# Forming the weighted expert rows on GpSimd instead of VectorE in a one-core decoder layer

## The chip, the cores and the metric
The kernel runs on one core of one Trainium2 chip. The metric is device time in microseconds of one execution; the time of a kernel is the median of its runs. All stretches and lines below are of one profiled execution of that core.

## The reference
One decoder layer on x of shape (4, 2048, 512), fp32 throughout: causal self-attention with one head and a position bias, then cross-attention of 16 heads over a context of 154 rows, then a mixture of experts; each part is added to its input and normalised over the 512 columns. The part that the change touches is the mixture of 8 experts with 32 inner columns each:

```python
s = _ln(r, g_r, b_r) + sigmoid(alpha) * _ln(c, g_c, b_c)     # one score per row and expert
topv, sel = jax.lax.top_k(s, 2)
w = jax.nn.softmax(topv, axis=-1)                            # weights of the two best
for e in range(8):
    h = silu(Vf @ W1[e].T + b1[e])                           # 32 columns
    out = h @ W2[e].T + b2[e]
    delta = delta + out * where(sel == e, w, 0).sum(-1)[:, None]
```

The kernel scales the 32 columns of each expert's `h` by that expert's weight ahead of the product with `W2`, so that the sum over experts is one product over 256 columns.

## The kernel before
The first half of the kernel (`attention_part`, to about 1316 us) is the self-attention. The second half (`post_part`) is the rest of the layer, and the change lies in it. It works on groups of 512 rows (`T` = 4 tiles of 128 rows), 16 groups in all. Four stages are overlapped: Q (queries and first scores) of group g, A (cross-attention) of group g-1, M (output projection, normalisation, gate) of group g-2 and F (experts and last normalisation) of group g-3. A loop of 13 passes (kind `QAMF`) holds all four; `Q`, `QAW` and `QAM` fill the pipeline, `AMF`, `MF` and `F` drain it. F, and so the step in question, runs 16 times: 13 in the loop and once in each of `AMF`, `MF` and `F`.

The order of the work is written out by hand in the strings `SCHEDULE`, `FILL` and `LAST` at the head of `post_part`. Each engine walks the same list and issues only what is its own, in that order, so a wait of an engine holds back everything behind it in the list on that engine. In the loop the step `weigh` stands in this row:

```
pT.1.0 pT.1.1 wo.2 norm.2 res.1 weigh pT.1.2 x2.0 scores.3 wa.2 wo.3 x2.1 exps.3.0 inv.0 pv.0 wa.3 exps.3.1 om.0 oT.0
```

The steps that the prediction speaks of:
- `weigh` (`weigh_hidden`, VectorE): from the ranks and exponentials of the scores it forms the weights (L1438 to L1441), halves them (`half_w`, L1443), puts their high and low parts beside the experts' rows in `hid` (L1444 to L1446), and multiplies the 4 x 256 columns of `hid` by `half_w`, each weight over 32 columns (L1448). That last one signals `hid_ready`.
- `hT.t` (TensorE L1113): waits for `hid_ready` and transposes the three chunks of tile t of `hid`; ScalarE (L1232) and VectorE (L1327) take the high and low parts; `yw.t` multiplies them by `W2`.
- `norm.n` (VectorE L1357, GpSimd L1040 and L1046): reciprocal row sums, a packed copy of the ends of the probabilities, and the widened reciprocals.
- `scores.n`: TensorE L1143; then VectorE adds the mask and takes row maxima in 8 pieces (L1348) and forms `shift` (L1351), which the exponentials (`exps`, ScalarE L1265) wait for.
- `wo.t` (TensorE): a product into one of two PSUM banks (`mmp`). `wa.t` (VectorE L1370, L1372, L1375): adds the residual, which frees the bank, and takes the moments; GpSimd L1071 to L1080 goes on from them.
- `inv.c` (TensorE L1167), then `pv.c` (L1178, L1180): the product with the values, into the bank that `wa.2` freed for c = 0.
- `oT.c` (GpSimd L1051), `ys.t` (VectorE L1455, L1457; GpSimd L1056, L1059), `y.t` (VectorE L1337, then a DMA out of GpSimd, L1064), `moments` (VectorE L1392 to L1400, then GpSimd L1084), `ranks` (VectorE L1407 to L1424).

Small dependent VectorE instructions are joined by `Chain.link`: each signals one semaphore and the next waits for it.

Of the kernel before, what the change touches and what calls it, by code (L numbers as in the profile page):

```python
# [27 lines left out]
P = 128  # L28
# [7 lines left out]
E, INNER, PV = 8, 32, 8  # L36
# [11 lines left out]
ALU = mybir.AluOpType  # L48
# [650 lines left out]
def post_part(nc, ident, ready, turned, wg_d, w2_d, x1_d, kT_d, vm_d, vr_d, mask_d, bg_d, alpha_d, gain_d, shift_d, out_d):  # L699
    T = 4  # L700
# [100 lines left out]
    with ExitStack() as scope:  # L801
# [3 lines left out]
        def sem(name):  # L805
            return scope.enter_context(nc.semaphore("p_" + name))
# [113 lines left out]
        silu_ready = sem("silu_ready")  # L920
        s_rel_ready = sem("s_rel_ready")
        s_exp_ready = sem("s_exp_ready")
        hid_ready = sem("hid_ready")
        y_full = sem("y_full")
        y_in = sem("y_in")
# [85 lines left out]
        @block.gpsimd  # L1011
        def _(pool):
            pool.memset(before[:], 1.0).then_inc(constants, 1)
            pool.memset(hid[:], 0.0).then_inc(constants, 1)
            pool.memset(minus_half[:], -0.5).then_inc(constants, 1)
            pool.memset(plus_half[:], 0.5).then_inc(constants, 1)
            pool.memset(probs_end[0][:], 0.0).then_inc(constants, 1)
            pool.memset(probs_end[1][:], 0.0).then_inc(constants, 1)
            pool.memset(eps[:], EPS).then_inc(constants, 1)
            pool.memset(minus_one[:], -1.0).then_inc(constants, 1)  # L1020
            pool.memset(ones[:], 1.0).then_inc(constants, 1)
            pool.wait_ge(constants, 9)
            pool.affine_select(out=before[:], in_=before[:], compare_op=ALU.is_gt, fill=0.0, base=0,
                               pattern=[[1, E], [-1, E]], channel_multiplier=0).then_inc(constants, 1)
            for at in (E * INNER + 16, E * INNER + 40):
                pool.memset(hid[:, :, at:at + 1], 1.0).then_inc(constants, 1)
            pool.wait_ge(constants, 12)
            pool.wait_ge(ready[2].loaded, 16)
            for c in range(C):
                square_part = ready[2].whole[:, c, c * P:(c + 1) * P]  # L1030
                pool.tensor_tensor(square_part, square_part, ident[:], ALU.add).then_inc(identity_added, 1)

            def body(kind, q, a, m, f, i):
                for what, *at in PLANS[kind]:
                    t = at[0] if at else 0
                    if what == "norm":
                        g = q if t == 0 else a
                        k = t % 2
                        pool.wait_ge(exp_done, g * (EXPS * NH) + EXPS * (t + 1))
                        pool.tensor_tensor(probs_end[k][:, :, 0:CREM], probs[k][:, :, P:CTX],  # L1040
                                           ones[:].unsqueeze(2).broadcast_to([P, HALF, CREM]),
                                           ALU.mult).then_inc(probs_ready, 1)
                        pool.wait_ge(inv_ready, g * NH + t + 1)
                        wide = [P, 2, 4, Q]
                        sums = inv_sum[:, t % 4, :].rearrange("p (t r) -> p t r", t=2)
                        pool.tensor_tensor(inv_wide[:, t % 4], sums.unsqueeze(3).broadcast_to(wide),  # L1046
                                           ones[:].unsqueeze(2).unsqueeze(3).broadcast_to(wide), ALU.mult) \
                            .then_inc(inv_spread, 1)
                    elif what == "oT":
                        pool.wait_ge(oT_hi_ready, a * C + t + 1)  # L1050
                        pool.tensor_tensor(oT[1][:, t, :], attended[:], oT[0][:, t, :].bitcast(F32), ALU.subtract) \  # L1051
                            .then_inc(oT_ready, 1)
                    elif what == "ys":
                        pool.wait_ge(mo_y_ready, f * T + t + 1)
                        k = t % 2
                        pool.tensor_tensor(spread_y[:, k:k + 1], mo_y[:, k, 1:2], eps[:], ALU.add) \  # L1056
                            .then_inc(spread_y_ready, 1)
                        pool.wait_ge(spread_y_ready, f * T + t + 1)
                        pool.tensor_tensor(rstd_y[:, k:k + 1], spread_y[:, k:k + 1], minus_half[:, 0:1],  # L1059
                                           ALU.pow).then_inc(rstd_y_ready, 1)  # L1060
                    elif what == "y":
                        pool.wait_ge(y_ready, f * T + t + 1)
                        pool.sem_inc(passed, 1)
                        pool.dma_start(out_d[bass.ds(f * T + t, 1)].rearrange("a p n -> p (a n)"),  # L1064
                                       y[t % 2][:]).then_inc(stored[t % 2], 16)
                    elif what == "ga":
                        pool.wait_ge(norm2_ready, m * T + t + 1)
                        pool.tensor_tensor(norm[:, t, :], norm2[:, t, :], plus_half[:], ALU.pow).then_inc(norm_ready, 1)
                    elif what == "wa":
                        pool.wait_ge(mo_a_ready, m * T + t + 1)  # L1070
                        pool.tensor_tensor(spread_a[:, t:t + 1], mo_a[:, t, 1:2], eps[:], ALU.add) \  # L1071
                            .then_inc(spread_a_ready, 1)
                        pool.wait_ge(spread_a_ready, m * T + t + 1)
                        pool.tensor_tensor(rstd_a[:, t:t + 1], spread_a[:, t:t + 1], minus_half[:, 0:1], ALU.pow) \
                            .then_inc(rstd_a_ready, 1)
                        pool.tensor_tensor(minus_mean[:, t:t + 1], mo_a[:, t, 0:1], minus_one[:], ALU.mult) \
                            .then_inc(minus_mean_ready, 1)
                        pool.wait_ge(rstd_a_ready, m * T + t + 1)
                        pool.wait_ge(minus_mean_ready, m * T + t + 1)
                        pool.tensor_tensor(offset_a[:, t:t + 1], minus_mean[:, t:t + 1], rstd_a[:, t:t + 1], ALU.mult) \  # L1080
                            .then_inc(offset_a_ready, 1)
                    elif what == "moments":
                        pool.wait_ge(spread_g_ready, m + 1)
                        pool.tensor_tensor(rstd_g[:], spread_g[:], minus_half[:], ALU.pow).then_inc(rstd_g_ready, 1)  # L1084

            for k, free in enumerate(stored):
                pool.dma_start(unused[:, k:k + 1], alpha_d.broadcast_to([P, 1])).then_inc(free, 16)
            iterations(pool, body)
            for k in range(2):
                pool.wait_ge(stored[k], 16 * G * T // 2 + 16)  # L1090
# [220 lines left out]
        def _(dve):  # L1311
            def body(kind, q, a, m, f, i):
# [6 lines left out]
                        dve.tensor_scalar(t[:, 1, :], t[:, 1, :], alpha[:, 0:1], None, ALU.mult).then_inc(tables, 1)  # L1319
                    dve.wait_ge(tables, 3)  # L1320
                chain_m = Chain(dve, chain_m_sem, T + 7)
                chain_f = Chain(dve, chain_f_sem, 10 + 8 + T)

                def low(out, hi, chunks, what, at):
                    k, _ = use("tr", kind, i, what, at)
# [106 lines left out]
                def weigh_hidden():  # L1432

                    dve.wait_ge(s_exp_ready, f + 1)
                    dve.wait_ge(silu_ready, f + 1)
                    w = weight[:]
                    w_hi, w_lo, w_hi_again = (hid[:, :, E * INNER + at:E * INNER + at + E] for at in (0, E, 32))
                    chain_f.link(dve.scalar_tensor_tensor(rank[:], rank[:], 1.5, s_exp[:], ALU.is_lt, ALU.mult), f)  # L1438
                    chain_f.link(dve.tensor_reduce(den[:], rank[:], X, ALU.add), f)
                    chain_f.link(dve.reciprocal(den[:], den[:]), f)  # L1440
                    chain_f.link(dve.tensor_tensor(w, rank[:], den[:].unsqueeze(2).broadcast_to([P, T, E]),  # L1441
                                                   ALU.mult), f)
                    chain_f.link(dve.tensor_scalar(half_w[:], w, 0.5, None, ALU.mult), f)  # L1443
                    chain_f.link(dve.tensor_copy(w_hi.bitcast(F32R), w), f)  # L1444
                    chain_f.link(dve.tensor_tensor(w_lo, w, w_hi, ALU.subtract), f)
                    chain_f.link(dve.tensor_copy(w_hi_again, w_hi), f)  # L1446
                    h = hid[:, :, 0:E * INNER]
                    dve.tensor_tensor(  # L1448
                        h.rearrange("p t (e j) -> p t e j", e=E), h.rearrange("p t (e j) -> p t e j", e=E),
                        half_w[:].unsqueeze(3).broadcast_to([P, T, E, INNER]), ALU.mult).then_inc(hid_ready, 1)  # L1450

                def mixture_moments(t):
                    dve.wait_ge(y_in, f * T + t + 1)
# [124 lines left out]
```

## Time and profile before

| | us |
|---|---|
| median of 3 runs | 2688.20 |
| lowest and highest | 2686.73, 2690.17 |
| the profiled execution | 2685.95 |
| its span in the profile | 2684.4 |

| engine | busy us | share of the span |
|---|---|---|
| TensorE (PE) | 2531.6 | 94% |
| VectorE (DVE) | 1384.4 | 52% |
| ScalarE (ACT) | 1227.7 | 46% |
| GpSimd (POOL) | 774.8 | 29% |

The 1.55 us between the profiled execution's time and its span lie around the traced instructions. Busy time is not a measure of peak work; queueing instructions are not counted. In the rows below, "idle before" or a bracket at the end of a line is the idle time of that engine just before the instruction, with what ended it. Bracketed releasers are inferred from semaphores. In the timeline a line begins with start and duration in us. The duration that the profile gives an instruction of VectorE includes the time in which it was issued and couldn't yet run.

### The profile page before, as it was taken

What the parts mean: (1) busy time and instruction counts of PE and PEld (TensorE: products, weight loads), DVE (VectorE), ACT (ScalarE), POOL (GpSimd) and SP (SyncE); (2) the same over time, 40 slices, a digit from 0 to 9 for tenths busy, and PEclk for the clock granted to TensorE, in tenths of its full rate; (3) what the DMA queues carried; (4) which work ended last, traced back from release to release, by engine and by line L of the source; (5) the groups of instructions that cost most, each with busy time, mean ns of one, the idle gap of its engine ahead of it and who ended that gap; (6) DMA issues with size and microseconds to landing.
All of it is one profiled execution on the core that took longest, in us unless ns stands there. A gap on an engine that the chain in (4) does not pass through costs nothing.

```text
span 2684.4 us, 46675 instructions
## 1 busy us (share of the span) xinstructions
PE 2531.6 (94%) x14248; PEld 1999.7 (74%) x14248; DVE 1384.4 (52%) x4767; ACT 1227.7 (46%) x3555; POOL 774.8 (29%) x1272
## 2 busy tenths in 40 slices
PE   8999999999999999999779999999999999999997
PEld 4778878888888888788546777777777777777776
DVE  1444345444444345443345666666666656666655
ACT  1322223222232223222377666666666666666652
POOL 2112111211122112121224333444334443334443
PEclk9999999999999999999879999999999999999999
DMA  3321122211222113211612222112222122222101
GB/s 144 106 83 61 48 78 91 63 55 56 76 91 63 48 56 106 67 60 35 181 36 62 70 63 73 57 50 65 73 63 73 40 67 69 63 73 61 49 25 40
DMA packets 129304, 183.81 MB, mean 68 GB/s; under 512 B 11490, under 2 KB 80227, under 8 KB 129124
## 3 DMA queue, kind: packets, MB, share of 16 engines
q1 hardware_dynamic: 102308, 93.80, 13.6%
q0 software_dynamic: 26816, 87.94, 9.9%
q8 instruction: 72, 1.18, 0.2%
q14 instruction: 108, 0.88, 0.1%
HBM read 110.56 MB, written 71.14 MB: 68 GB/s over the span
## 4 chain that ended last, share of the span: by engine, by line
PE 27%; DVE 11%; ACT 7%; issue 5%; POOL 1%; DVEq 0%; ACTq 0%; DMA 0%; POOLq 0%
PE p_mmp L56 5%; PE p_mmp L58 5%; PE p_mmp L57 5%; DVE post_probs L1348 4%; ACT post_probs L1265 4%; PE p_trp L1156 2%; PE p_mmp L1180 2%; PE p_mmp L1178 2%; PE p_trp L1113 2%; PE p_scores L1143 1%; DVE post_x L1370 1%; ACT post_qT L1281 1%; ACT post_hT_hi L1232 1%; DVE post_stats L1372 1%; PE p_trp L1160 1%
## 5 line engine op out<-in xcount | busy, mean ns | idle before, releaser
L1265 ACT ACTIVATE post_probs<-post_probs,post_shift 128x154 f32<-128x154 f32 x1024 | 418.4, 412 | 148.3 <-DVE post_shift L1351 142.5
L580 ACT ACTIVATE attn_pT_hi<-a_trp 128x512 fp32r<-128x512 f32 (+3 forms) x160 | 84.9, 531 | 529.6 <-PE a_trp L507 529.6
L1348 DVE CUSTOM_DVE_ANT_0 post_probs<-p_scores,post_mask_row 128x154 f32<-128x154 f32 x1024 | 254.4, 313 | 65.5 <-PE p_scores L1143 58.6
L56 PE MATMUL scores<-attn_xT_hi,attn_qT_lo 128*128 128x512 f32 (+3 forms) x640 | 230.8, 361 | 8.3 <-issue 4.9
L58 PE MATMUL scores<-attn_xT_hi,attn_qT_hi 128*128 128x512 f32 (+3 forms) x640 | 231.2, 361 | 0.0
L57 PE MATMUL scores<-attn_xT_lo,attn_qT_hi 128*128 128x512 f32 (+3 forms) x640 | 230.8, 361 | 0.0
L56 PE MATMUL a_mmp<-attn_v_hi,attn_pT_lo 128*128 128x512 f32 x544 | 223.1, 410 | 2.2 <-DVE attn_pT_lo L651 2.2
L58 PE MATMUL a_mmp<-attn_v_hi,attn_pT_hi 128*128 128x512 f32 x544 | 214.0, 393 | 0.0
L57 PE MATMUL a_mmp<-attn_v_lo,attn_pT_hi 128*128 128x512 f32 x544 | 212.9, 391 | 0.0
L659 DVE CUSTOM_DVE_ANT_0 attn_probs<-scores,attn_alibi 128x512 f32<-128x512 f32 (+3 forms) x160 | 97.8, 611 | 195.1 <-PE scores L58 189.6
L1265 ACT ACTIVATION_READ_ACCUMULATOR post_probs<-post_probs,post_shift 128x1 f32 x1024 | 192.8, 188 | 0.0
L426 POOL DMA_DIRECT2D x<-attn_res x64 | 37.7, 588 | 457.4 <-DVE attn_res L681 428.4
L1156 PEld LDWEIGHTS p_trp<-ident,post_probs 128*128 128x128 f32 x1024 | 121.0, 142 | 51.0 <-issue 40.4
L421 POOL TENSOR_TENSOR attn_spread<-attn_moments,attn_eps 128x1 f32<-128x1 f32 x64 | 23.1, 361 | 462.3 <-DVE attn_moments L676 462.3
L651 DVE TENSOR_TENSOR attn_pT_lo<-a_trp,attn_pT_hi 128x512 fp32r<-128x512 f32 (+3 forms) x160 | 96.8, 606 | 105.2 <-ACT attn_pT_hi L580 103.5
L1156 PE MATMUL p_trp<-ident,post_probs 128*128 128x128 f32 x1024 | 137.5, 275 | 7.4 <-DVE post_x2T_lo L1327 6.8
L56 PEld LDWEIGHTS scores<-attn_xT_hi,attn_qT_lo 128*128 128x128 f32 x640 | 121.9, 190 | 26.7 <-issue 9.3
L1251 ACT ACTIVATE post_pT<-p_trp 128x512 f32<-128x512 f32 x256 | 135.5, 579 | 5.0 <-PE p_trp L1156 4.9
L57 PEld LDWEIGHTS scores<-attn_xT_lo,attn_qT_hi 128*128 128x128 f32 x640 | 122.0, 191 | 17.4
L58 PEld LDWEIGHTS scores<-attn_xT_hi,attn_qT_hi 128*128 128x128 f32 x640 | 122.1, 191 | 15.6
L563 ACT ACTIVATE attn_v_hi<-a_mmp 128x512 fp32r<-128x512 f32 x64 | 38.2, 597 | 195.6 <-PE a_mmp L58 192.8
L639 DVE TENSOR_TENSOR attn_v_lo<-a_mmp,attn_v_hi 128x512 fp32r<-128x512 f32 x64 | 44.2, 691 | 159.7 <-ACT attn_v_hi L563 159.7
(247 smaller groups left out, 6570.1 us busy)
## 6 DMA issues: line engine op xcount, KB each, us to landing
attn_x_in<-xT_tiles_in SPq DMA_DIRECT2D x64, 256.0 KB, 3.1
attn_res<-x_rows_in POOLq DMA_DIRECT2D x64, 256.0 KB, 3.2
x<-attn_res POOLq DMA_DIRECT2D x64, 256.0 KB, 2.4
x1T_hi<-attn_x1T_hi POOLq DMA_DIRECT2D x64, 256.0 KB, 2.9
x1T_lo<-attn_x1T_lo POOLq DMA_DIRECT2D x64, 256.0 KB, 3.3
post_x1T_hi<-x1T_hi SPq DMA_DIRECT2D x64, 256.0 KB, 5.0
post_x1T_lo<-x1T_lo SPq DMA_DIRECT2D x64, 256.0 KB, 7.2
post_x_res<-x SPq DMA_DIRECT2D x64, 256.0 KB, 2.6
```

Source lines behind the costliest of these rows:

```text
L56: pe.matmul(out, ll, rh, start=start, stop=False, skip_group_check=skip)
L57: pe.matmul(out, lh, rl, start=False, stop=False, skip_group_check=skip)
L58: return pe.matmul(out, lh, rh, start=False, stop=stop, skip_group_check=skip)
L580: act.activation(pT[m % 2][0][:, 0:w], trp[bank_of("tr", kind, key)][:, 0:w], ACT.Copy) \
L651: dve.tensor_tensor(pT_lo[:, 0:w], trp[k][:, 0:w], pT_hi[:, 0:w].bitcast(F32), ALU.subtract).then_inc(tr_free[k], 1)
L659: dve.tensor_tensor_reduce(probs[i % 2][:, start:start + w], scores[k][:, 0:w], bias[:, at:at + w], 1.0, CUT, ALU.add, ALU.max, chunk_max[ ...
L1113: last = pe.transpose(out[:, c * P:(c + 1) * P], src[:, c * P:(c + 1) * P], ident[:])
L1156: last = pe.transpose(out[:, r * P:(r + 1) * P], probs[at % 2][:, 4 * k + r, 0:P], ident[:])
L1178: pe.matmul(out[r * DH:(r + 1) * DH, :], vm[:, h * DH:(h + 1) * DH], pT[:, r, :], start=True, stop=False, skip_group_check=True)
L1251: act.activation(pT[:, 0:4, t * P:(t + 1) * P], trp[k][:].rearrange("p (r n) -> p r n", r=4), ACT.Copy).then_inc(tr_free[k], 1)
L1265: act.activation(head, head, ACT.Exp, bias=shift[:, at % 2, j:j + 1], scale=float(DH) ** -0.5, accum_out=row_sum[:, at % 2, j:j + 1]).then ...
L1348: dve.tensor_tensor_reduce(probs[n % 2][:, j, :], scores[:, j % 4, at:at + CTX], mask_row[:], 1.0, CUT, ALU.add, ALU.max, row_max[:, j:j + ...
```

## The change
The product at L1448 goes from VectorE to GpSimd. The copy at L1446 ends the VectorE part of the step and signals a new semaphore, `weights_ready`; it is no longer a link of the chain, whose count falls by one. GpSimd gets a branch for the step `weigh` in its walk over the list: it waits for `silu_ready` and `weights_ready`, forms the product in place, and signals `hid_ready`. The place of `weigh` in the list stays, so on GpSimd the product stands behind `norm.2` and ahead of `wa.2` in the loop.

```diff
+        weights_ready = sem("weights_ready")
...
+                    elif what == "weigh":
+                        pool.wait_ge(silu_ready, f + 1)
+                        pool.wait_ge(weights_ready, f + 1)
+                        h = hid[:, :, 0:E * INNER].rearrange("p t (e j) -> p t e j", e=E)
+                        pool.tensor_tensor(h, h, half_w[:].unsqueeze(3).broadcast_to([P, T, E, INNER]),
+                                           ALU.mult).then_inc(hid_ready, 1)
...
-                chain_f = Chain(dve, chain_f_sem, 10 + 8 + T)
+                chain_f = Chain(dve, chain_f_sem, 10 + 7 + T)
...
-                    chain_f.link(dve.tensor_copy(w_hi_again, w_hi), f)
-                    h = hid[:, :, 0:E * INNER]
-                    dve.tensor_tensor(
-                        h.rearrange("p t (e j) -> p t e j", e=E), h.rearrange("p t (e j) -> p t e j", e=E),
-                        half_w[:].unsqueeze(3).broadcast_to([P, T, E, INNER]), ALU.mult).then_inc(hid_ready, 1)
+                    dve.tensor_copy(w_hi_again, w_hi).then_inc(weights_ready, 1)
```

## Rows read from the trace of the kernel before

**Rows 1.** The page: busy time of each engine, share of the span, instructions.
```profile
PE 2531.6 (94%) x14248; PEld 1999.7 (74%) x14248; DVE 1384.4 (52%) x4767; ACT 1227.7 (46%) x3555; POOL 774.8 (29%) x1272
```

**Rows 2.** Busy us in a stretch of one loop pass: then PE clock, DMA share, GB/s.
```profile
1976.00:2058.00 82.00, 77.94 (x513) 59.19 (x514) 51.08 (x222) 54.61 (x183) 32.70 (x55) 1.00 0.25 63
```

**Rows 3.** Waits of TensorE, 1450 to 2684 us: us in total, times, longest.
```profile
PE p_mmp L1178 <- DVE post_x L1370: 23.8, 14, 1.8
...
PE p_trp L1113 <- DVE post_hid L1448: 3.8, 1, 3.8
```

**Rows 4.** Timeline of VectorE around the product in one loop pass.
```profile
1976.19 0.43 DVE L1446 COPY post_hid<-post_hid 128x32 f32<-128x32 f32 x1
1976.65 1.58 DVE L1448 TENSOR_TENSOR post_hid<-post_hid,post_half_w 128x1024 f32<-128x1024 f32 x1
1978.16 0.30 DVE L1348 CUSTOM_DVE_ANT_0 post_probs<-p_scores,post_mask_row 128x154 f32<-128x154 f32 x1
...
1980.17 0.17 DVE L1351 TENSOR_SCALAR post_shift<-post_row_max 128x8 f32<-128x8 f32 x1
1980.36 0.69 DVE L1370 TENSOR_TENSOR post_x<-p_mmp,post_x_res 128x512 f32<-128x512 f32 x1
```

**Rows 5.** Timeline of TensorE in the same pass.
```profile
1978.75 0.60 PE L1167 MATMUL p_trp<-ident,post_inv_wide 128*128 128x128 f32 x4
1981.11 1.07 PE L1178 MATMUL p_mmp<-post_pT,post_vm 128*32 128x512 f32 x8 [1.76 <-DVE post_x L1370]
...
1986.92 0.49 PE L1113 MATMUL p_trp<-ident,post_hid 128*128 128x128 f32 x3
```

**Rows 6.** Timeline of GpSimd in the same pass.
```profile
1976.05 0.54 POOL L1040 TENSOR_TENSOR post_probs_end<-post_probs,post_ones 128x208 f32<-128x208 f32 x1
1976.54 0.61 POOL L1046 TENSOR_TENSOR post_inv_wide<-post_inv_sum,post_ones 128x256 f32<-128x256 f32 x1
...
1982.20 0.19 POOL L1071 TENSOR_TENSOR post_spread_a<-post_mo_a,post_eps 128x1 f32<-128x1 f32 x1 [5.04 <-DVE post_mo_a L1375]
```

**Rows 7.** GpSimd's groups by form: busy us, mean ns, idle before.
```profile
L1051 POOL TENSOR_TENSOR post_oT_lo<-post_attended,post_oT_hi 128x512 fp32r<-128x512 f32 x64 | 82.2, 1284 | 121.9 <-ACT post_oT_hi L1270 120.2
L1046 POOL TENSOR_TENSOR post_inv_wide<-post_inv_sum,post_ones 128x256 f32<-128x256 f32 x128 | 77.8, 608 | 26.4 <-DVE post_inv_sum L1357 26.4
L1040 POOL TENSOR_TENSOR post_probs_end<-post_probs,post_ones 128x208 f32<-128x208 f32 x128 | 68.1, 532 | 150.5 <-ACT post_probs L1265 150.5
...
L1031 POOL TENSOR_TENSOR post_wv<-post_wv,ident 128x128 f32<-128x128 f32 x4 | 1.7, 452 | 0.1
```

**Rows 8.** Timelines of GpSimd and VectorE around 2608 us.
```profile
2608.09 1.29 POOL L1051 TENSOR_TENSOR post_oT_lo<-post_attended,post_oT_hi 128x512 fp32r<-128x512 f32 x1 [1.64 <-ACT post_oT_hi L1270]
...
2608.13 1.28 DVE L1395 TENSOR_SCALAR post_mean<-post_mean 128x8 f32<-128x8 f32 x1
```

**Rows 9.** All instances of three VectorE lines: duration ns min/median/max.
```profile
L1348 DVE CUSTOM_DVE_ANT_0 post_probs<-p_scores,post_mask_row x1024: 303/314/322, 1323.5 to 2590.8; 128x154 f32<-128x154 f32 x171
...
L1395 DVE TENSOR_SCALAR post_mean<-post_mean x16: 170/171/1285, 1467.4 to 2647.1; 128x8 f32<-128x8 f32 x16
...
L1448 DVE TENSOR_TENSOR post_hid<-post_hid,post_half_w x16: 1224/1580/1582, 1484.9 to 2660.2; 128x1024 f32<-128x1024 f32 x16
```

**Rows 10.** Timelines of VectorE and TensorE in the pass AMF.
```profile
2548.75 1.23 DVE L1448 TENSOR_TENSOR post_hid<-post_hid,post_half_w 128x1024 f32<-128x1024 f32 x1
...
2551.90 0.17 DVE L1351 TENSOR_SCALAR post_shift<-post_row_max 128x8 f32<-128x8 f32 x1
...
2552.82 0.64 PE L1178 MATMUL p_mmp<-post_pT,post_vm 128*32 128x512 f32 x4 [0.89 <-DVE post_x L1370]
```

**Rows 11.** Timelines of VectorE and GpSimd in the last pass, F.
```profile
2660.23 1.22 DVE L1448 TENSOR_TENSOR post_hid<-post_hid,post_half_w 128x1024 f32<-128x1024 f32 x1
...
2668.08 0.18 DVE L1457 BATCH_NORM_AGGREGATE post_mo_y<-post_stats 128x2 f32<-128x6 f32 x1 [0.15 <-DVE post_stats L1455]
...
2668.36 0.18 POOL L1056 TENSOR_TENSOR post_spread_y<-post_mo_y,post_eps 128x1 f32<-128x1 f32 x1 [12.23 <-DVE post_mo_y L1457]
```

## The prediction, made before the changed kernel ran

> **What bounds the kernel now.** I read the page first: TensorE is busy for 94% of the span, VectorE for 52%, GpSimd for 29% [rows 1]. A busy VectorE instruction taken away is therefore worth nothing by itself; it counts where TensorE waits for what stands behind it. Second, the stretch of one pass of the loop: TensorE is busy for 77.94 of 82.00 us at full clock, so some 4.1 us of a pass are idle [rows 2]. Third, TensorE's waits over the second half. The largest is `pv.0` (L1178) waiting for VectorE's `wa.2` (L1370): 23.8 us in 14 waits, none over 1.8 [rows 3]. Fourteen is 13 passes of the loop and AMF. For the product itself TensorE waits once only, 3.8 us [rows 3]; that is the last pass, F.
>
> Fourth, the timelines of one pass around that wait. On VectorE the product starts at 1976.65 and is recorded with 1.58 us, the mask additions of `scores.3` begin at 1978.16, `shift` at 1980.17, and `wa.2` runs from 1980.36 to 1981.05 [rows 4]. TensorE has finished `inv.0` at 1979.35 and starts `pv.0` at 1981.11, after 1.76 us of idling [rows 5]. So the product stands in front of the very instruction that TensorE waits for, in every pass. Once VectorE starts `scores.3` sooner, `wa.2` and `pv.0` come sooner; up to about 1.7 us a pass can be had before `inv.0` becomes the limit.
>
> **What is removed.** Without the product, VectorE is free for `scores.3` at 1976.65 instead of 1978.16: 1.51 us [rows 4]. Taken alone this would put `shift` at 1980.17 - 1.51 = 1978.66. Of the recorded 1.58 us, 0.36 are no work: the shortest instance takes 1.22 [rows 9]. So this one really ran from 1976.65 + 0.36 = 1977.01. GpSimd's L1046 is recorded until 1976.54 + 0.61 = 1977.15 [rows 6], so VectorE got going 0.14 us before GpSimd's recorded end.
>
> **What is added, and the price of the product on GpSimd.** No row has this product on GpSimd, so I bound its duration, d. Its two nearest relatives are products with an operand repeated over the columns: 208 columns take 532 ns and 256 take 608 [rows 7]. The line through both gives 608 + 768 x 76/48 ns = 1.82 us for 1024 columns; with the 0.19 us of a one-column instruction [rows 6] as fixed part, 0.19 + 1024 x (0.608 - 0.19)/256 = 1.86 us. The other pair has two full operands: 128 columns in 452 ns and 512 in 1284 [rows 7], which gives 1284 + 512 x 832/384 ns = 2.39 us. I take 1.85, since the new instruction is a multiplication, has one full operand and one repeated over 32 columns, and so is nearest to L1040; 1.82 and 2.4 stay as the ends.
>
> The Trainium skill (GPSIMD Engine Reference, section "Elementwise — side-by-side cycle accounting") speaks against the change: it puts a two-operand elementwise instruction on GpSimd at some 2.6 cycles per column whatever the operands, 4497 ns for 2048 columns against 2293 on VectorE, and concludes that elementwise work belongs on VectorE. My estimate from that page is half of 4497 ns, 2.25 us, and the gain would be nearer 12 us than the sum below. The rows of the full operands agree with the page; those of the repeated ones are cheaper than it says.
>
> **When it starts, and the new wait.** GpSimd comes to the product behind `norm.2`. L1046 ends at 1977.15. It began itself at 1976.54, 0.05 us before the recorded end of L1040 in front of it, so the product starts at about 1977.10; the weights are ready at 1976.62 [rows 4, 6], so GpSimd doesn't wait for them. It ends at 1978.95. Behind it on GpSimd stands `wa.2`'s L1071, which sat idle 5.04 us until 1982.20 [rows 6] and has room. Who needs the result is `hT.0` at 1986.92 [rows 5], some 1.4 us sooner after the change: still over 6 us later. So a product slower than VectorE's costs nothing there.
>
> But while GpSimd runs a wide instruction, some of VectorE's are held. At 2608.13 a `tensor_scalar` of 8 columns, L1395, took 1.28 us against a median of 171 ns, beside L1051 of GpSimd, which ran until 2609.38; it really ran from 2608.13 + 1.28 - 0.17 = 2609.24, again 0.14 before GpSimd's recorded end [rows 8, 9]. `shift` (L1351) is the same form of instruction. The mask additions are not held: of 1024, none took over 322 ns [rows 9]. So of what VectorE now does beside the product only `shift` is caught. It can run from 1977.10 + 1.85 - 0.14 = 1978.81 instead of 1978.66. The gain per pass is 1980.17 - 1978.81 = **1.36 us**; in general 3.21 - d, at most 1.51. It lies within the 1.76 us of TensorE's wait, of which about 0.4 stays.
>
> **The sum.** Loop: 13 x 1.36 = 17.7 us less. AMF: here the product took 1.23, VectorE comes to `shift` about 1.14 us sooner, at 2550.76. GpSimd's product, started at about 2548.75, lets go at 2548.75 + 1.85 - 0.14 = 2550.46, so nothing is held; TensorE's wait is 0.89 [rows 10] and nearly all of it goes: 0.85 less. MF: TensorE waits for the product in F alone [rows 3], and no scores stand behind it in MF; I take nothing, though VectorE is rid of some 1.2 us there. F: nothing covers the product. It ran from 2660.23 to 2661.45. A handover from VectorE to GpSimd takes 2668.36 - 2668.26 = 0.10 us [rows 11], so GpSimd starts at about 2660.30 and ends at 2662.15: 0.7 more. The semaphore count and the changed link cost nothing that I can see; the same instruction ends the chain. Total: 17.7 + 0.85 - 0.7 = **17.8 us less**. The profiled execution took 2685.95 (span 2684.4 and 1.55 around it) and would take 2668.1; it lay 2.25 under the median of 2688.2, so against the median I forecast **2670.4**.
>
> A measurement of this kernel can tell some 0.2%, 5.4 us, from no change.
>
> **Rivals.**
> 1. *The product takes as long as with two full operands*, d = 2.4. For it: the pair L1031 and L1051 [rows 7], and that the repeated operand here changes every 32 columns, while L1040's is one value. `shift` is then held until 1979.36, a pass gains 0.81, the loop 10.5, AMF 0.85, and F loses 1.25: 10.1 less, 2678.1. Chance 0.20.
> 2. *TensorE meets another wait sooner and gives the gain back.* Of the 4.1 us of idle time in a pass, 2.3 are elsewhere [rows 2, 3], behind ScalarE's and VectorE's copies out of PSUM. Those follow TensorE's own transposes and so move with it, which speaks against. If all is lost, F alone is left: 2688.9; if half, about 2680. Chance 0.12, of which 0.05 for half or more kept.
> 3. *Slower.* One mechanism: the product keeps VectorE's `shift` back for longer than the product on VectorE did. By the terms above the balance 13 x (3.21 - d) + (3.29 - d) - (d - 1.15) is zero at d = 3.08 us, and beyond that every pass lengthens the wait of `pv.0`. It would need GpSimd to be slowed by VectorE's traffic, or to pay for each run of 32 columns. With twice my price, d = 3.7, it is 15 x 0.62 = 9.3 more, 2697.5. Against it: no group of GpSimd's wide rows comes near 3 ns a column [rows 7]. Chance 0.08.
>
> If `shift` isn't held at all, a pass gains 1.51 and the total is 19.8, 2668.4; I count this to the forecast, whose chance is 0.60. Its own range is 2668 to 2674.
>
> **How the numbers follow.** The range has to reach from the unheld `shift` (2668.4, with 1 us for the measurement) over the second price (2678.1) to half a gain (2680): 2667.5 to 2680.5 holds 0.60 + 0.20 + some 0.03. Faster by over 0.2%: 0.60 + 0.20 + 0.05 = 0.85. Within 0.2%: the rest of rival 2, 0.07. Slower: 0.08.
>
> **What would show each step.** The group of L1448 is gone from VectorE, and one of 16 with 128x1024 stands on GpSimd at 1.8 to 1.9 us. `scores.3` begins right behind the copy L1446. `shift` of that step is recorded with some 0.3 us, where 0.17 was the rule; 0.8 would mean rival 1, over 1.7 rival 3. TensorE's wait L1178 for L1370 falls from 23.8 to about 5 us in all, with the other waits unchanged; if they grow, rival 2 holds. The wait of `hT.0` in F rises from 3.8 to 4.5. I am wrong if the wait at `pv.0` stays above 1 us a pass, or if it goes and the span doesn't follow.

## The result, and the profile after

| | before | after |
|---|---|---|
| median us | 2688.15 (4 runs) | 2666.8 (4 runs) |
| lowest to highest | 2686.73 to 2690.17 | 2665.55 to 2670.14 |
| profiled execution, its span | 2685.95, 2684.4 | 2667.76, 2666.3 |

The ratio after to before is 0.9919, with a 95% interval of 0.9906 to 0.9931: the change saves 21.4 us, 0.8%. The interval reaches from 18.5 to 25.3 us less. The forecast was 17.8 less, 2670.4, with a range that began at 2667.5. The direction and the place were right and the gain was larger than the range allowed. The two profiled executions differ by 18.2 us only. That the medians give 3 us more is part of what had to be explained.

Lines behind L923 of the kernel before have moved: by one as far as GpSimd's branch for `weigh`, where the product is now L1071, and by seven behind it, so that `shift` is L1358, `wa` L1377, `inv` L1174 and `pv` L1185. The page's engine line, answering to [rows 1]:

```profile
PE 2526.7 (95%) x14248; PEld 1996.6 (75%) x14248; DVE 1362.1 (51%) x4751; ACT 1227.8 (46%) x3555; POOL 805.0 (30%) x1288
```

GpSimd has 16 instructions and 30 us more, VectorE 16 fewer and 22 us less. TensorE's waits from 1450 us on, against [rows 3] (in total, times, longest):

```profile
PE p_trp L1120 <- POOL post_hid L1071: 4.6, 1, 4.6
PE p_mmp L1185 <- DVE post_x L1377: 4.6, 13, 0.4
PE p_mmp L56 <- DVE post_x L1377: 4.2, 8, 0.8
```

The wait of `pv.0` (L1185) has gone from 23.8 us to 4.6. The wait of the last pass for `hid` rose from 3.8 to 4.6. The third line is the product `wo.2`, which waits for `wa.0` to free its bank. One pass, the timelines of GpSimd, VectorE and TensorE, against [rows 4 to 6]:

```profile
2047.21 0.54 POOL L1041 TENSOR_TENSOR post_probs_end<-post_probs,post_ones 128x208 f32<-128x208 f32 x1
2047.70 0.61 POOL L1047 TENSOR_TENSOR post_inv_wide<-post_inv_sum,post_ones 128x256 f32<-128x256 f32 x1
2048.28 1.92 POOL L1071 TENSOR_TENSOR post_hid<-post_hid,post_half_w 128x1024 f32<-128x1024 f32 x1
2051.95 0.19 POOL L1078 TENSOR_TENSOR post_spread_a<-post_mo_a,post_eps 128x1 f32<-128x1 f32 x1 [1.76 <-DVE post_mo_a L1382]
```
```profile
2047.35 0.43 DVE L1453 COPY post_hid<-post_hid 128x32 f32<-128x32 f32 x1
2047.70 0.31 DVE L1355 CUSTOM_DVE_ANT_0 post_probs<-p_scores,post_mask_row 128x154 f32<-128x154 f32 x1
...
2049.72 0.50 DVE L1358 TENSOR_SCALAR post_shift<-post_row_max 128x8 f32<-128x8 f32 x1
2050.14 0.68 DVE L1377 TENSOR_TENSOR post_x<-p_mmp,post_x_res 128x512 f32<-128x512 f32 x1
```
```profile
2049.91 0.60 PE L1174 MATMUL p_trp<-ident,post_inv_wide 128*128 128x128 f32 x4
2050.87 1.07 PE L1185 MATMUL p_mmp<-post_pT,post_vm 128*32 128x512 f32 x8 [0.36 <-DVE post_x L1377]
```

The mask additions (L1355) begin at 2047.70, beside the end of the copy, where 1.5 us of product used to lie between. The product stands on GpSimd from 2048.28 to 2050.20. `shift` is recorded with 0.50 us where it takes 0.17 alone: it got going at 2049.72 + 0.50 - 0.17 = 2050.05, 0.15 before GpSimd's recorded end. The same holds in all 13 passes; here are all instances of the two lines (duration in ns, min/median/max), and those of the copy that ends VectorE's part of the step:

```profile
L1071 POOL TENSOR_TENSOR post_hid<-post_hid,post_half_w x16: 1900/1917/1921, 1483.8 to 2641.5; 128x1024 f32<-128x1024 f32 x16
```
```profile
L1358 DVE TENSOR_SCALAR post_shift<-post_row_max x128: 170/172/501, 1323.9 to 2572.4; 128x8 f32<-128x8 f32 x128
```
```profile
L1453 DVE COPY post_hid<-post_hid x16: 180/430/526, 1482.9 to 2641.2; 128x32 f32<-128x32 f32 x16
```

The copy is held too. It takes 0.18 us alone and is recorded with 0.43 in every pass of the loop, beside GpSimd's L1041; in the lines above it got going at 2047.35 + 0.25 = 2047.60, 0.15 before the recorded end of L1041. The kernel before has the same (181 and 429 ns), so the prediction lost nothing by leaving it out; but the step still pays 0.25 us a pass in both kernels for a hold that no run here took away.

**The passes are not alike.** The first VectorE instruction of a pass is the reciprocal of `norm.1`. The idle time before it, from the last VectorE work of the pass before, is put down to "issue": the engine goes round the loop. I call it the turn. Two reciprocals of the changed kernel, and TensorE behind the second:

```profile
2035.30 0.20 DVE L1364 RECIPROCAL post_inv_sum<-post_row_sum 128x8 f32<-128x8 f32 x1 [3.11 <-issue]
...
2116.24 0.20 DVE L1364 RECIPROCAL post_inv_sum<-post_row_sum 128x8 f32<-128x8 f32 x1 [3.66 <-issue]
...
2123.68 0.51 PE L56 MATMUL p_mmp<-post_wo_hi,post_oT_lo 128*128 128x512 f32 x1 [0.63 <-DVE post_x L1377]
```

After the longer turn everything behind it on VectorE is late, and `wo.2` waits 0.63 us for `wa.0`. Measured from the end of the copy in `weigh` to the next one, passes with a turn of 3.11 to 3.13 last 80.38 to 80.47 us; the pass with 3.66 lasts 80.95. In the first profile of the kernel before, 11 of 12 turns are 3.11 to 3.15 us, and those passes last 81.92 on average; the pass with 3.33 lasts 82.17.

### The profile page after: what moved, and what is told of

It reads as the page before. It is cut to its first block, busy times and chain, and to the rows that moved or that the text cites. A ratio compares the mean times of both kernels' runs of the same rounds, so it can differ in the third digit from the quotient of the medians.

```text
span 2666.3 us, 46678 instructions
## 1 busy us (share of the span) xinstructions
PE 2526.7 (95%) x14248; PEld 1996.6 (75%) x14248; DVE 1362.1 (51%) x4751; ACT 1227.8 (46%) x3555; POOL 805.0 (30%) x1288
## 4 chain that ended last, share of the span: by engine, by line
PE 31%; ACT 8%; DVE 7%; issue 4%; POOL 1%; DVEq 0%; ACTq 0%; DMA 0%; POOLq 0%
PE p_mmp L56 6%; PE p_mmp L58 6%; PE p_mmp L57 6%; ACT post_probs L1272 5%; DVE post_probs L1355 3%; PE p_trp L1163 3%; PE p_mmp L1187 2%; PE p_mmp L1185 2%; PE p_scores L1150 2%; PE p_trp L1120 2%; ACT post_qT L1288 1%; PE p_trp L1167 1%; ACT post_hT_hi L1239 1%; PE p_trp L1174 1%; ACT post_pT L1258 1%
## 5 line engine op out<-in xcount | busy, mean ns | idle before, releaser
L1355 DVE CUSTOM_DVE_ANT_0 post_probs<-p_scores,post_mask_row 128x154 f32<-128x154 f32 x1024 | 253.5, 314 | 65.7 <-PE p_scores L1150 58.9
L426 POOL DMA_DIRECT2D x<-attn_res x64 | 37.7, 588 | 457.7 <-DVE attn_res L681 428.7
```

The source lines that it names most:

```text
L1355: dve.tensor_tensor_reduce(probs[n % 2][:, j, :], scores[:, j % 4, at:at + CTX], mask_row[:], 1.0, CUT, ALU.add, ALU.max, row_max[:, j:j + ...
```

## The experiments

The experiments ran on three chips, each beside the kernel before. Its median was 2692.14 us on the first chip (seven runs), 2689.2 on the second (19) and 2689.93 on the third (13). So I give each run's difference to the kernel before and its interval, and lengths of passes of its profiled execution. The changed kernel ran beside the experiments on the second chip only, 22.0 us below the kernel before there. The runs without a product, with two products, with the product behind `wa.3` and with later loads are from the first chip; what they gain or lose against the changed kernel is read from their passes.

### No product at all

```diff
-                    elif what == "weigh":
-                        pool.wait_ge(silu_ready, f + 1)
-                        pool.wait_ge(weights_ready, f + 1)
-                        h = hid[:, :, 0:E * INNER].rearrange("p t (e j) -> p t e j", e=E)
-                        pool.tensor_tensor(h, h, half_w[:]...).then_inc(hid_ready, 1)
...
-                    dve.tensor_copy(w_hi_again, w_hi).then_inc(weights_ready, 1)
+                    dve.tensor_copy(w_hi_again, w_hi).then_inc(hid_ready, 1)
```

> Leaves out the product of the experts' rows with the halved weights on both engines (hid is used unscaled); the copy L1446 signals hid_ready. Theory (the gain is VectorE's time ahead of shift, less what GpSimd holds of shift): shift is recorded with 0.17 us in every pass, TensorE's wait of pv.0 for wa.2 falls to under 0.1 us a pass, so it is 0.33 us a pass (4.3 us in the loop) and 1.9 us in F better than the changed kernel: about 2660 to 2661. Rival (GpSimd's product costs nothing in the loop, the 0.35 us left at pv.0 has another cause): only F gains, about 2665.

Measured: 2664.14 us, 28.0 less than before, ratio 0.9890 (0.9873 to 0.9906). `shift` takes 0.17 and `wa.2` follows:

```profile
2049.53 0.17 DVE L1352 TENSOR_SCALAR post_shift<-post_row_max 128x8 f32<-128x8 f32 x1
2049.72 0.69 DVE L1371 TENSOR_TENSOR post_x<-p_mmp,post_x_res 128x512 f32<-128x512 f32 x1
```

The wait of `pv.0` is 0.15 us, not under 0.1, and passes with a turn of 3.12 last 80.21 to 80.24, 0.2 less than in the changed kernel and not 0.33. In F the transposes wait 2.5 us for `hid`, where the changed kernel's wait 4.6. The rival (only F gains) is out: every pass is shorter. The order of effects is the theory's, the size of the hold was overrated: of the 0.33 us that `shift` is held, 0.2 reach TensorE. The absolute forecast (2660 to 2661) was too low on this chip.

### Two products on GpSimd

```diff
+                        pool.tensor_tensor(h, h, ones[:].unsqueeze(2).unsqueeze(3).broadcast_to([P, T, E, INNER]),
+                                           ALU.mult).then_inc(once, 1)
+                        pool.wait_ge(once, f + 1)
                         pool.tensor_tensor(h, h, half_w[:]...
```

> GpSimd first multiplies the same 1024 columns by one, waits for that, and then forms the product: twice 1.92 us. Theory (VectorE's shift is held only while one wide GpSimd instruction runs, and gets its turn between two): in the loop shift arrives 1.45 us after the first begins, is let go at 1.78 as in the changed kernel, and the loop keeps its length; AMF and F lose some 2 us each: about 2671. Rival (GpSimd's occupancy as such sets the pass, or no turn is had between the two): shift waits for both, each pass is 2 us longer, about 2697.

Measured: 2671.68 us, 20.5 less than before, ratio 0.9922 (0.9905 to 0.9938). The rival had put it at 2697, the theory at about 2671. GpSimd's timeline and VectorE's in one pass:

```profile
2047.07 1.90 POOL L1072 TENSOR_TENSOR post_hid<-post_hid,post_ones 128x1024 f32<-128x1024 f32 x1
2049.05 1.91 POOL L1075 TENSOR_TENSOR post_hid<-post_hid,post_half_w 128x1024 f32<-128x1024 f32 x1
2050.92 0.19 POOL L1082 TENSOR_TENSOR post_spread_a<-post_mo_a,post_eps 128x1 f32<-128x1 f32 x1
```
```profile
2048.51 0.48 DVE L1362 TENSOR_SCALAR post_shift<-post_row_max 128x8 f32<-128x8 f32 x1
2048.91 0.68 DVE L1381 TENSOR_TENSOR post_x<-p_mmp,post_x_res 128x512 f32<-128x512 f32 x1
```

`shift` gets its turn between the two, and the loop keeps its length: 80.43 us with a turn of 3.13. In AMF, where `shift` comes 2.2 us behind the copy and meets the second instruction, it is recorded with 1.83 us and `pv.0` waits 1.45. The transposes of F wait 6.6 us. So GpSimd can work twice as long on the product for nothing in the loop, as long as `shift` meets an early end.

### The same product, begun later

```diff
+                        first = h[:, 0:2]
+                        pool.tensor_tensor(first, first, ones[:].unsqueeze(2).unsqueeze(3).broadcast_to([P, 2, E, INNER]),
+                                           ALU.mult).then_inc(once, 1)
+                        pool.wait_ge(once, f + 1)
                         pool.tensor_tensor(h, h, half_w[:]...
```

> GpSimd first multiplies two tiles (512 columns) by one and waits for that; the product then begins some 1.1 us later and, at 1.92 us, still runs long after VectorE has come to shift. Theory: shift is let go only 0.14 us before the product's end, so it is recorded with 1.5 to 1.7 us, the wait at pv.0 is 1.4 to 1.6 us and each pass is 1.1 us longer than in the changed kernel: 13 x 1.1 + 1.1 in F, and up to 0.5 in AMF: 15 to 16 us slower, although GpSimd works less than in the run with two products of 1024. Rival (the total of GpSimd's work decides): less slow than that run, by half.

Measured: 2684.57 us (10 runs), against 2667.17 for the changed kernel on the same chip: 17.4 slower (15 to 16 were expected), with less work on GpSimd than the run above.

```profile
1973.92 1.04 POOL L1073 TENSOR_TENSOR post_hid<-post_hid,post_ones 128x512 f32<-128x512 f32 x1
1975.04 1.91 POOL L1076 TENSOR_TENSOR post_hid<-post_hid,post_half_w 128x1024 f32<-128x1024 f32 x1
```
```profile
1975.37 1.61 DVE L1363 TENSOR_SCALAR post_shift<-post_row_max 128x8 f32<-128x8 f32 x1
1976.89 0.68 DVE L1382 TENSOR_TENSOR post_x<-p_mmp,post_x_res 128x512 f32<-128x512 f32 x1
```
```profile
1977.62 1.07 PE L1190 MATMUL p_mmp<-post_pT,post_vm 128*32 128x512 f32 x8 [1.48 <-DVE post_x L1382]
```

`shift` arrives 0.33 us after the product has begun and really runs at 1975.37 + 1.61 - 0.17 = 1976.81, 0.14 before the product's end. A pass with a turn of 3.11 lasts 81.50, 1.1 more than in the changed kernel, as expected. The two runs show that neither GpSimd's load nor the arrival of `hid` sets the loop, but the end of whatever wide GpSimd instruction `shift` meets.

### The product behind wa.3

```diff
+            def weigh_rows(f):
+                pool.wait_ge(silu_ready, f + 1)
+                pool.wait_ge(weights_ready, f + 1)
+                h = hid[:, :, 0:E * INNER].rearrange("p t (e j) -> p t e j", e=E)
+                pool.tensor_tensor(h, h, half_w[:]...).then_inc(hid_ready, 1)
...
-                    elif what == "weigh":
+                    elif what == "weigh" and kind in APART:
+                        weigh_rows(f)
...
+                        if t == 3 and f is not None and kind not in APART:
+                            weigh_rows(f)
```

The last two lines stand at the end of GpSimd's branch for `wa`.

> On GpSimd the product stands behind the steps of wa.3 instead of ahead of wa.2, in the loop and AMF. Theory: it no longer runs beside shift, which is recorded with 0.17 us; the wait at pv.0 falls from 0.35 to under 0.1 us; hT.0 comes later still. 0.3 us a pass less than the changed kernel, about 2662. Rival (the hold matters nowhere, or the late product and its followers oT.0 and norm.3 become late): the same as the changed kernel or slower, 2667 or more.

Measured: 2665.95 us, where about 2662 was expected; 26.2 less than before, ratio 0.9901 (0.9885 to 0.9918).

```profile
2045.91 0.17 DVE L1363 TENSOR_SCALAR post_shift<-post_row_max 128x8 f32<-128x8 f32 x1
2046.11 0.69 DVE L1382 TENSOR_TENSOR post_x<-p_mmp,post_x_res 128x512 f32<-128x512 f32 x1
```

Passes with a turn of 3.13 last 80.22 to 80.25, as without any product: 0.2 less than with the product ahead of `wa.2`. `hT.0` now waits up to 0.2 us for the late product, in all 13 passes, and it costs nothing that the passes show. The wait at `pv.0` fell to 0.15 us and not under 0.1, and the gain is two thirds of the 0.3 us a pass that were expected. In the times it is 13 x 0.2 = 2.6 us, which this run's spread (2660.8 to 2666.5) can't separate; the profile alone shows it.

### The loads of the values later

```diff
-                    elif what == "values" and kind != "QAW":
-                        sp.wait_ge(out_ready, a * C)
-                        load_values(a)
...
+                        if at == 0 and a is not None:
+                            sp.wait_ge(out_ready, a * C)
+                            load_values(a)
```

The new lines stand behind the residual loads in SyncE's branch for `res`.

> The loads of the values (vm, vr; 512 KB) are issued behind the residual load of res.0 instead of as soon as om.3 of the pass before is done. In the changed kernel VectorE's first instruction of a pass (reciprocal of norm.1) begins 3.1 to 3.8 us after its last of the pass before, while these loads fill the DMA engines, and passes with 3.6 are 0.5 us longer than those with 3.1. Theory (the fetch of VectorE's code at the loop's turn queues behind these loads): the idle time falls well under 3.1 us and is the same in every pass, every pass lasts at most 80.4 us, about 2662 or less. Rival (the turn has its own length, whatever the DMA engines do): idle time and passes as before, 2667.

Measured: 2663.0 us, 29.1 less than before, ratio 0.9893 (0.9877 to 0.9910). Here are VectorE's 12 turns in the changed kernel, then in this one (total, count, longest):

```profile
DVE post_inv_sum L1364 <- issue: 41.1, 12, 3.8
```
```profile
DVE post_inv_sum L1364 <- issue: 37.6, 12, 3.4
```

The theory was half right. The turn has a length of its own, 3.10 to 3.12 us, which the loads don't cause: 12 x 3.11 = 37.3. Longer ones became rare: seven of 12 turns over 3.3 us in the changed kernel, one of 12 here. In the long turn shown above, which ended at 2116.24, the changed kernel issued the 512 KB of values at 2112.87 and 2113.29, and from 2113.8 to 2115.8 the DMA engines were busy for 0.83 of the time.

The traces say more, packet by packet. Inside every turn a packet of 8 KB runs on the queue that the profile calls instruction. Take the two profiles of the kernel before and the two of the changed kernel, and count from VectorE's last work before the turn. In the 25 turns of up to 3.15 us the packet has landed after 1.53 to 1.69 us; in the 20 turns over 3.3 us only after 2.01 to 2.39, since it either started late or took over 0.8 us instead of 0.33 to 0.48. So a long turn goes with a late instruction packet. The loads ran in all of those turns, the short ones too: they make a long turn possible and not certain. And the one turn of 3.38 us in the run here has no load in it and still a late start of its packet (1.50 instead of 1.2 us). That the packet waits behind the loads' packets in a DMA engine fits most of this and isn't shown.

The gain here is 7.1 us more than the changed kernel's own on the other chip. By the turns 3.5 of it are explained; for the rest there is no run of the changed kernel on this chip.

### The two kernels again, and the kernel before with late loads

> The kernel before, unchanged, for its passes in another execution. Its first profile had a turn of 3.11 to 3.15 us in 11 of 12 passes and lay 2.2 us under its median. Theory (the loads of the values can lengthen the turn in this kernel too, and the first profile was a quick execution): several passes over 82.0 us, each by what its turn is over 3.12. Rival (long turns came with the change): all passes at 81.9.

> The changed kernel, unchanged, on the same chip as the others of this call. Theory: passes of 80.4 us where the turn is 3.11, longer by the rest of the turn in others, and 21 to 26 us less than the kernel before on this chip; pv.0 waits 0.35 us in every pass.

> The kernel before (product on VectorE) with the loads of the values behind res.0. Theory (the loads lengthen some of VectorE's turns in either kernel, and this is apart from the change): turns of 3.11 to 3.2 us nearly everywhere, passes of 81.9 us, the wait of pv.0 stays at 1.76, some 2 to 6 us less than the kernel before. Rival (only the changed kernel gains from it): as the kernel before.

| | us, median | ratio to before | 12 turns, total, longest | passes |
|---|---|---|---|---|
| before again | 2687.91 | 0.9992 (0.9982 to 1.0001) | 40.8, 4.0 | 81.93 to 83.96 |
| after again | 2667.17 | 0.9920 (0.9903 to 0.9936) | 41.1, 4.0 | 80.41 to 81.31 |
| before, loads late | 2686.21 | 0.9982 (0.9973 to 0.9992) | 38.1, 3.4 | 81.91 to 82.23 |

The kernel before has the long turns too. Its first profile, on which the prediction rests, was one with hardly any, and its profiled execution here took 2692.94 us. Late loads help it as well, by 0.2%: the interval is just clear of one, while the same kernel against itself (before again) gave 0.9992. Passes with a turn of 3.11 or 3.12 last 81.93 to 81.95 before, one apart that is told of next, and 80.41 to 80.43 after: **1.52 us a pass** for the change by itself.

Two of the 12 passes of the second profile of before, 83.66 and 83.96 us, have another cause. The first of them in stretches of 2 us (busy time of each engine; the PE clock, DMA share and GB/s stand at the end), and TensorE's timeline:

```profile
2062.06:2064.06 2.00, 0.71 (x6) 0.38 (x4) 1.94 (x16) 0.25 (x1) 0.00 (x0) 1.00 0.00 0
2064.06:2066.06 2.00, 1.52 (x9) 0.47 (x10) 1.81 (x4) 2.00 (x10) 0.35 (x2) 0.93 0.00 0
2066.06:2068.06 2.00, 2.00 (x6) 1.07 (x5) 1.66 (x4) 1.59 (x8) 1.34 (x5) 0.50 0.47 131
2068.06:2070.06 2.00, 2.00 (x11) 1.83 (x10) 0.30 (x2) 1.61 (x3) 1.60 (x4) 0.72 0.74 195
```
```profile
2064.54 1.07 PE L1178 MATMUL p_mmp<-post_pT,post_vm 128*32 128x512 f32 x8 [1.78 <-DVE post_x L1370]
2065.54 1.89 PE L1180 MATMUL p_mmp<-post_pT,post_vr 128*128 128x512 f32 x2
```

Behind the 1.78 us of idling at `pv.0` the granted clock fell from 1.00 to 0.50, that is from 2.4 to 1.2 GHz, and came back some 3 us later. L1180 took 1.89 us where an ordinary pass has 1.13. Such a pass is 1.7 us longer than its neighbours. It happened in 2 of the 36 loop passes of the three profiles of kernels with the product on VectorE, and in none of the 96 of the eight others, of which seven idle 0.4 us or less at `pv.0`. That the removed wait also removes this risk fits, but the eighth, with the late product and 1.48 us of waiting, had none in its 12 either; it isn't shown.

### The three together

The product on GpSimd behind `wa.3`, the loads behind `res.0`, and in F alone the product on VectorE as before:

```diff
+                    if kind == "F":
+                        dve.wait_ge(weights_ready, f + 1)
+                        h = hid[:, :, 0:E * INNER].rearrange("p t (e j) -> p t e j", e=E)
+                        dve.tensor_tensor(h, h, half_w[:]...).then_inc(hid_ready, 1)
```

> The product behind wa.3 on GpSimd, the values' loads behind res.0, and in F alone the product on VectorE again. Theory, by the separate runs: passes of 80.2 us with turns of 3.11 nearly everywhere; shift at 0.17; the first transpose of F waits 3.8 us for hid as in the kernel before: 2658 on the chip of the earlier call, 6 to 8 us less than the changed kernel. Rival: the late product and the late loads meet, and hT.0 or pv.0 waits: no better than either alone.

Measured: 2659.15 us against 2667.17 for the changed kernel on the same chip, 8.0 less (6 to 8 were expected), and 0.9885 (0.9868 to 0.9901) of the kernel before: 30.1 us less. TensorE's waits:

```profile
PE p_trp L1125 <- DVE post_hid L1462: 3.8, 1, 3.8
...
PE p_trp L1125 <- POOL post_hid L1038: 2.4, 13, 0.2
PE p_mmp L1190 <- DVE post_x L1382: 1.4, 9, 0.2
PE p_mmp L56 <- DVE post_x L1382: 0.8, 4, 0.3
```

Passes last 80.14 to 80.44 us, the longest turn is 3.33. It is the best version of this study.

## Why the prediction was partly wrong

**What held.** The mechanism was right in each step. The product's removal frees VectorE ahead of `shift` and `wa.2`, and TensorE's wait at `pv.0` shrinks: forecast about 0.4 us left, measured 0.35. The product on GpSimd was put at 1.85 us and takes 1.92. It starts 0.49 us behind the end of the copy; forecast 0.48. `shift` is held in the loop alone and let go 0.14 to 0.15 us before GpSimd's recorded end, as forecast, though it is recorded with 0.50 us and not with 0.3. MF: nothing. From the copy in F to the span's end it is 24.9 us instead of 24.2: 0.7 more, as forecast. The stretch between the copies of AMF and MF is 1.0 shorter; forecast 0.85.

The rule of the Trainium skill (GPSIMD Engine Reference, section "Elementwise — side-by-side cycle accounting") that gave an estimate of 2.25 us was not borne out: 1.92 us is (1.92 - 0.19) / 1024 = 1.69 ns a column, near the products with a repeated operand and not the pair with two full ones. Rival 1 fell with it.

**The step that failed** is the term "the gain per pass is 1.36 us". Like for like it is 1.52, and 13 x 0.16 = 2.1 us are missing from the sum. The prediction timed `shift` and let `wa.2` and `pv.0` follow it at the old distance. Three things came in its place:

- The product took 0.07 us more than 1.85, which took 0.07 away.
- `wa.2` began 0.19 us behind the start of `shift` before and begins 0.09 behind its real start now. `wa.2` was issued while `shift` was held, which fits, and I hadn't counted it: 0.1 came back. Together, with 0.02 in small change, `pv.0` starts 3.08 us behind the copy instead of 4.49, a gain of 1.41.
- The last 0.1 lies elsewhere. At a turn of 3.11 or 3.12, `wo.2` waited 0.17 to 0.20 us for `wa.0` before and 0.07 to 0.10 after. I had taken only the largest wait and treated this one, 2.7 us in 12 passes, as fixed.

The trace shows where on VectorE this last part arises: in the last mask additions before the turn. Here are the second and third of the eight pieces, before and after:

```profile
2364.72 0.31 DVE L1348 CUSTOM_DVE_ANT_0 post_probs<-p_scores,post_mask_row 128x154 f32<-128x154 f32 x1
...
2365.07 0.32 DVE L1348 CUSTOM_DVE_ANT_0 post_probs<-p_scores,post_mask_row 128x154 f32<-128x154 f32 x1
```
```profile
1784.58 0.31 DVE L1355 CUSTOM_DVE_ANT_0 post_probs<-p_scores,post_mask_row 128x154 f32<-128x154 f32 x1
...
1784.82 0.31 DVE L1355 CUSTOM_DVE_ANT_0 post_probs<-p_scores,post_mask_row 128x154 f32<-128x154 f32 x1
```

The third begins 0.35 us behind the second before and 0.24 after. From there through the turn to `wa.0`, VectorE stands 0.12 to 0.14 us sooner against TensorE than it did. The same holds in all 12 passes of every profile: from the first of the eight pieces to the last it is 1.78 to 1.80 us in the three with the product on VectorE and 1.67 to 1.69 in the eight others. Why, in instructions that the change didn't touch, stays open.

With 1.52 the sum is 13 x 1.52 + 1.0 - 0.7 = 20.1 us, 2668.1, which lies inside the range.

**The two profiles.** They differ by 18.2 us, and that this is so near the forecast of 17.8 is chance. Like for like it would be 20.1. The changed kernel's turns took 3.4 us more in all (41.1 against 37.7), and it reached its first `weigh` 1.55 us sooner, at 1483.29 instead of 1484.84, where nothing had been changed yet: 20.1 - 3.4 + 1.55 = 18.2. Over the eleven profiles this first point lies between 1481.15 and 1485.03, a spread that no step of the prediction reckoned with.

**The rest, 1.3 us** between 20.1 and the 21.4 of the medians, lies well within the interval of the measurement (18.5 to 25.3), and no run explains it. Turns over 3.11 add up to 0.9 us to a pass, in either kernel, and a clock drop in the loop, seen in the kernel before alone, 1.7. Another drop stands in the drain: in the first pair both executions had it (0.79 mean clock in one stretch of 8 us), in the repeated changed kernel it was absent and the stretch from AMF to MF 1.6 us shorter. The forecast carried "2.25 under the median" over as a constant. Since the changed kernel's executions have the same spread of turns, that did no harm to the difference; but the range was drawn from the bounds of one price, with 1 us for all this at its lower end, and 0.7 us decided.

Rival 2 (the gain is given back at another wait) didn't come: the long turns reappear as a wait of `wo.2` (4.2 us), but the kernel before has that as well (5.5 us in its second profile). Rival 3 (slower) didn't come, but its mechanism is real: `shift` let go 1.1 us later made every pass 1.1 us longer.

## What to carry to other kernels

Moving work to GpSimd was worth what it took from the VectorE chain that TensorE waits for, not the busy time, and the price was not GpSimd's longer time but which small VectorE instruction met it: doubling the work cost nothing where that instruction found a gap between two GpSimd instructions, and shifting the same work by 1.1 us cost nearly the whole gain. So place a wide GpSimd instruction beside VectorE instructions that aren't held, here the mask additions, which read PSUM, and cut it where a held one comes. Before working out a small change from one profile, look at the spread over its loop passes; here one per cent of a pass came and went with the turn of the loop, and two with the clock.

## What the runs showed of the hardware

- A `tensor_scalar` of 8 columns on VectorE waits for the end of a running wide GpSimd instruction: 0.17 us alone, 0.50 us beside the product, 1.61 when it came 0.33 us after the product's start, 1.83 in AMF with two. It starts 0.14 to 0.15 us before GpSimd's recorded end, also between two GpSimd instructions of which the second waits for the first. A copy of 32 columns in SBUF is held as well (0.43 instead of 0.18 us). The mask additions, which read PSUM, are not: of 1024, none took over 322 ns in the kernel before.
- VectorE's turn of the loop takes 3.08 to 3.15 us at the shortest. With 512 KB of loads in it, it took up to 4.0; with the loads elsewhere 3.4 at most. Each turn over 3.3 us of the two kernels goes with an instruction packet of 8 KB that landed 2.01 to 2.39 us into it, instead of 1.53 to 1.69.
- The granted clock fell to 0.50 after 1.78 us without work in two of 36 like passes, at 1.7 us each; the other 34 passed without.
